# A post-norm Mamba and mixture-of-experts layer: the combine stage in the experts' block, four buffers, uneven blocks

### What does this kernel compute?

```python
D_MODEL, D_INNER, NHEADS, E, TOP_K, I = 256, 512, 8, 16, 4, 176
# u: (4, 1024, 256) float32
def reference(...):
    x = u
    x = _layernorm(x + mamba(x))      # in-projection, convolution, state-space scan, out-projection
    x = _layernorm(x + moe(x))        # shared expert + 4 of 16 experts
    return x

def moe(x):
    shared = (silu_and_mul(x @ shared_gate_up_w.T) @ shared_down_w.T) * sigmoid(x @ sgate_w.T)
    topk_w, topk_ids = top_k(softmax(x @ gate_w.T), 4)
    for e in range(16):
        coef = sum(where(topk_ids == e, topk_w, 0), -1)
        acc += (silu_and_mul(x @ w13[e].T) @ w2[e].T) * coef[:, None]
    return shared + acc
```

### Which lines change?

The combine is built as programs of the five engines and appended to the experts' programs in the same block, so that no meeting of all engines lies between them. SyncE waits for the last scatter to each table and then issues the loads; GpSimd no longer waits for them at its end. The sums, the small values and the result rows get four buffers instead of two, with the waits and the store semaphores to match. The 8 blocks of 4 tiles become 10 blocks of 2, 2, 4, 4, 4, 4, 4, 4, 2, 2 tiles. The operations on a tile are the same.

```diff
--- before.py
+++ after.py
@@ -121,6 +121,7 @@
         self.scattered = [sem(f"scattered{j}") for j in range(2 * QB)]
         self.acc_out = [sem("acc_out0"), sem("acc_out1")]
         self.padded = sem("padded")
+        self.summed = [sem(f"summed{j}") for j in range(TABLES)]
 
 
 class Programs:
@@ -246,16 +247,19 @@
         plan = Plan(nc, kept, keep, kept.sem)
         scan = mamba(nc, kept, plan, uT, u, w_in, conv_w, conv_b, dt_bias, a_log, d_skip, norm_w, w_out, gate, up, down)
         rows, weights = experts(nc, kept, plan, up, down)
+        last = combine(nc, kept, out)
         with nc.Block() as block:
             @block.sync
             def _(sp):
                 scan.sync(sp, weights)
                 rows.sync(sp)
+                last.sync(sp)
 
             @block.gpsimd
             def _(pool):
                 scan.gpsimd(pool)
                 rows.gpsimd(pool)
+                last.gpsimd(pool)
 
             @block.tensor
             def _(pe):
@@ -266,12 +270,13 @@
             def _(act):
                 scan.scalar(act, weights)
                 rows.scalar(act)
+                last.scalar(act)
 
             @block.vector
             def _(dve):
                 scan.vector(dve, weights)
                 rows.vector(dve)
-        combine(nc, kept, out)
+                last.vector(dve)
 
 
 def until(eng, sem, count):
@@ -1421,7 +1426,7 @@
         hlo_ready = sem("hlo_ready")
         d_made = sem("d_made")
         yo_ready = sem("yo_ready")
-        scattered = [sem(f"scattered{j}_e") for j in range(TABLES)]
+        scattered = kept.summed
 
         def loads(t):
 
@@ -1488,9 +1493,6 @@
                 pool.indirect_dma_start(
                     kept.sums[t % TABLES], bass.IndirectOffsetOnAxis(ap=y_row[:, r:r + 1].bitcast(U32), axis=0),
                     yo[:, t % YO], None, compute_op=ALU.add).then_inc(scattered[t % TABLES], 16)
-            for j in range(TABLES):
-                pool.wait_ge(scattered[j], primed(len(range(j, TILES, TABLES)) * 16))
-
         def tensor(pe):
             pe.wait_ge(kept.place_ready, 1)
             pe.wait_ge(table_ready, 3)
@@ -1653,24 +1655,24 @@
 
 def combine(nc, kept, out):
 
-    TB = 4
-    NB = NC // TB
+
+    PARTS = [2, 2] + [4] * ((NC - 8) // 4) + [2, 2]
+    FIRST = [sum(PARTS[:i]) for i in range(len(PARTS))]
+    NB, TB = len(PARTS), max(PARTS)
+    IN, OUT = 4, 4
     with ExitStack() as ctx:
         def sb(name, shape, dt=F32):
             return ctx.enter_context(nc.sbuf_tensor(name, shape, dt))
 
-        def sem(name):
-            return ctx.enter_context(nc.semaphore(name))
-
-        IN = 4
+        sem = kept.sem
         ys = sb("ys", [P, IN, TABLES, TB, DM])
-        sm = sb("sm", [P, 2, TB, DM])
-        bst = sb("bst_c", [P, 2, TB, 6])
-        mv = sb("mv_c", [P, 2, TB, 2])
-        vare = sb("vare_c", [P, 2, TB])
-        rstd = sb("rstd_c", [P, 2, TB])
-        shift = sb("shift", [P, 2, TB])
-        res = sb("res_c", [P, 2, TB, DM])
+        sm = sb("sm", [P, OUT, TB, DM])
+        bst = sb("bst_c", [P, OUT, TB, 6])
+        mv = sb("mv_c", [P, OUT, TB, 2])
+        vare = sb("vare_c", [P, OUT, TB])
+        rstd = sb("rstd_c", [P, OUT, TB])
+        shift = sb("shift", [P, OUT, TB])
+        res = sb("res_c", [P, OUT, TB, DM])
 
         ys_in = [sem(f"ys_in{j}") for j in range(IN)]
         pair_ready = sem("pair_ready")
@@ -1680,78 +1682,82 @@
         std_ready = sem("std_ready_c")
         shift_ready = sem("shift_ready")
         res_ready = sem("res_ready_c")
-        written = [sem("written0"), sem("written1")]
+        written = [sem(f"written{j}") for j in range(OUT)]
 
         def block_rows(t, i):
 
-            n = TB * P
-            return t[i * n:(i + 1) * n, :].rearrange("(p j) d -> p j d", p=P)
-
-        with nc.Block() as block:
-            @block.sync
-            def _(sp):
-                for i in range(NB):
-                    if i >= IN:
-                        sp.wait_ge(sum_ready, i - IN + 1)
-                    for j in range(TABLES):
-                        sp.dma_start(ys[:, i % IN, j], block_rows(kept.sums[j], i)).then_inc(ys_in[i % IN], 16)
-                for j in range(2):
-                    sp.wait_ge(written[j], NB // 2 * 16)
-
-            @block.vector
-            def _(dve):
-                def stats(i):
-                    y = ys[:, i % IN]
-                    dve.wait_ge(ys_in[i % IN], (i // IN + 1) * 16 * TABLES)
-                    dve.tensor_tensor(y[:, 0], y[:, 0], y[:, 1], ALU.add).then_inc(pair_ready, 1)
-                    if i >= 2:
-                        dve.wait_ge(res_ready, i - 1)
-                    dve.wait_ge(pair_ready, i + 1)
-                    dve.tensor_tensor(sm[:, i % 2], y[:, 0], y[:, 2], ALU.add).then_inc(sum_ready, 1)
-                    dve.wait_ge(sum_ready, i + 1)
-                    for j in range(TB):
-                        s = dve.bn_stats(bst[:, i % 2, j], sm[:, i % 2, j])
-                    s.then_inc(stats_ready, 1)
-                    dve.wait_ge(stats_ready, 2 * i + 1)
-                    for j in range(TB):
-                        s = dve.bn_aggr(mv[:, i % 2, j], bst[:, i % 2, j])
-                    s.then_inc(stats_ready, 1)
-                    dve.wait_ge(stats_ready, 2 * i + 2)
-                    dve.tensor_scalar(vare[:, i % 2], mv[:, i % 2, :, 1], EPS, None, ALU.add).then_inc(var_ready, 1)
-
-                def finish(i):
-
-                    dve.wait_ge(std_ready, i + 1)
-                    dve.scalar_tensor_tensor(shift[:, i % 2], mv[:, i % 2, :, 0], -1.0, rstd[:, i % 2], ALU.mult,
-                                             ALU.mult).then_inc(shift_ready, 1)
-
-                for i in range(NB):
-                    stats(i)
-                    if i:
-                        finish(i - 1)
-                finish(NB - 1)
-
-            @block.gpsimd
-            def _(pool):
-                for i in range(NB):
-                    if i >= 2:
-                        pool.wait_ge(res_ready, i - 1)
-                    pool.wait_ge(var_ready, i + 1)
-                    pool.tensor_tensor(rstd[:, i % 2], vare[:, i % 2], kept.half[:].to_broadcast([P, TB]),
-                                       ALU.pow).then_inc(std_ready, 1)
-
-            @block.scalar
-            def _(act):
-                for i in range(NB):
-                    act.wait_ge(shift_ready, i + 1)
-                    if i >= 2:
-                        act.wait_ge(written[i % 2], i // 2 * 16)
-                    for j in range(TB):
-                        r = act.activation(res[:, i % 2, j], sm[:, i % 2, j], ACT.Identity, bias=shift[:, i % 2, j:j + 1],
-                                           scale=rstd[:, i % 2, j:j + 1])
-                    r.then_inc(res_ready, 1)
-                    act.wait_ge(res_ready, i + 1)
-                    act.dma_start(block_rows(out, i), res[:, i % 2]).then_inc(written[i % 2], 16)
+            a, n = FIRST[i] * P, PARTS[i] * P
+            return t[a:a + n, :].rearrange("(p j) d -> p j d", p=P)
+
+        def sync(sp):
+            for j in range(TABLES):
+                sp.wait_ge(kept.summed[j], primed(len(range(j, TILES, TABLES)) * 16))
+            for i in range(NB):
+                if i >= IN:
+                    sp.wait_ge(sum_ready, i - IN + 1)
+                for j in range(TABLES):
+                    sp.dma_start(ys[:, i % IN, j, 0:PARTS[i]], block_rows(kept.sums[j], i)).then_inc(ys_in[i % IN], 16)
+            for j in range(OUT):
+                sp.wait_ge(written[j], len(range(j, NB, OUT)) * 16)
+
+        def vector(dve):
+            def stats(i):
+                n, k = PARTS[i], i % OUT
+                y = ys[:, i % IN, :, 0:n]
+                dve.wait_ge(ys_in[i % IN], (i // IN + 1) * 16 * TABLES)
+                for j in range(1, TABLES - 1):
+                    dve.tensor_tensor(y[:, 0], y[:, 0], y[:, j], ALU.add).then_inc(pair_ready, 1)
+                    dve.wait_ge(pair_ready, i * (TABLES - 2) + j)
+                if i >= OUT:
+                    dve.wait_ge(res_ready, i - OUT + 1)
+                dve.tensor_tensor(sm[:, k, 0:n], y[:, 0], y[:, TABLES - 1], ALU.add).then_inc(sum_ready, 1)
+                dve.wait_ge(sum_ready, i + 1)
+                for j in range(n):
+                    s = dve.bn_stats(bst[:, k, j], sm[:, k, j])
+                s.then_inc(stats_ready, 1)
+                dve.wait_ge(stats_ready, 2 * i + 1)
+                for j in range(n):
+                    s = dve.bn_aggr(mv[:, k, j], bst[:, k, j])
+                s.then_inc(stats_ready, 1)
+                dve.wait_ge(stats_ready, 2 * i + 2)
+                dve.tensor_scalar(vare[:, k, 0:n], mv[:, k, 0:n, 1], EPS, None, ALU.add).then_inc(var_ready, 1)
+
+            def finish(i):
+
+                n, k = PARTS[i], i % OUT
+                dve.wait_ge(std_ready, i + 1)
```

(32 more changed lines are left out.)

### What does the profiler show before the change?

How to read it: one execution, slowest core, us unless ns; L and a number is a source line. 1 busy time by engine, 2 the same in 40 slices (tenths; PEclk the granted TensorE clock), 3 DMA queues, 4 the chain that set the end, 5 groups by cost and what they waited for, 6 DMA issues and landing times. The chain is left out here.

```text
span 1118.0 us, 20249 instructions
## 1 busy us (share of the span) xinstructions
PE 963.8 (86%) x5908; PEld 833.6 (75%) x5908; DVE 748.1 (67%) x2207; ACT 593.5 (53%) x1341; POOL 561.0 (50%) x491
## 2 busy tenths in 40 slices
PE   5278999999999999999999998858999999999500
PEld 4256788788887788887777776657999999999500
DVE  4458678778688677788678755567655555555365
ACT  4355545646546455466365433447666666666323
POOL 0022322635535435545355456646777777777622
PEclk9589899999999899999899989879999999999855
DMA  5000180211111210111111334836787877877595
GB/s 187 22 28 5 56 285 12 77 50 34 49 35 36 74 53 35 49 34 45 42 34 55 111 112 152 266 87 100 128 130 124 132 128 126 132 126 129 63 394 206
DMA packets 84432, 110.25 MB, mean 99 GB/s; under 512 B 12073, under 2 KB 70377, under 8 KB 84201
## 3 DMA queue, kind: packets, MB, share of 16 engines
q0 software_dynamic: 26832, 36.13, 19.8%
q1 hardware_dynamic: 56345, 68.65, 19.4%
q10 hardware_dynamic: 1152, 4.19, 0.9%
HBM read 53.08 MB, written 55.59 MB: 97 GB/s over the span
## 5 line engine op out<-in xcount | busy, mean ns | idle before, releaser
L1488 POOL DMA_INDIRECT sums<-yo,y_row x143 | 225.3, 1575 | 96.9 <-ACT yo L1584 62.0
L1501 PE MATMUL bank<-we,xT 128*128 x858 | 158.3, 334 | 4.8 <-DVE we L1454 4.2
L667 POOL DMA_INDIRECT x_rows<-x,sloti x128 | 140.9, 1101 | 36.5 <-issue 29.3
L1501 PEld LDWEIGHTS bank<-we,xT 128*128 128x128 f32 x858 | 138.6, 191 | 6.3 <-issue 6.2
L708 PE MATMUL bank<-x1T,sup 128*128 128x256 f32 x704 | 124.8, 300 | 3.4 <-DVE hf L1213 3.3
L698 POOL TENSOR_TENSOR rstd<-vare,half 128x1 f32<-128x1 f32 x32 | 17.9, 559 | 190.8 <-DVE vare L1334 190.8
L949 ACT ACTIVATE gs<-bank 128x256 f32<-128x256 f32 x80 | 30.7, 383 | 156.0 <-PE bank L710 155.6
L1501 PE MATMUL bank<-we,hTe 88*128 x858 | 112.5, 280 | 0.7 <-ACT hTe L1570 0.7
L708 PEld LDWEIGHTS bank<-x1T,sup 128*128 128x128 f32 x704 | 101.8, 195 | 10.8 <-DVE hf L1213 5.2
L1501 PEld LDWEIGHTS bank<-we,hTe 88*128 88x128 f32 x858 | 109.0, 189 | 1.0 <-issue 1.0
L1610 DVE TENSOR_TENSOR xT<-bank,xT 128x256 fp32r<-128x256 f32 x143 | 54.3, 420 | 79.1 <-ACT xT L1564 79.1
(11 more groups left out here) (216 smaller groups left out, 2158.5 us busy)
## 6 DMA issues: line engine op xcount, KB each, us to landing
xr<-x_rows SPq DMA_DIRECT2D x143, 132.5 KB, 3.0
ys<-sums SPq DMA_DIRECT2D x24, 512.0 KB, 10.4
sums<-padrow SPq DMA_DIRECT2D x2, 4096.0 KB
raw_e<-in_up SPq DMA_DIRECT2D x16, 352.0 KB
uTb<-in_uT SPq DMA_DIRECT2D x8, 512.0 KB, 4.1
ut<-in_u SPq DMA_DIRECT2D x32, 128.0 KB, 2.0
sums<-acc SPq DMA_DIRECT2D x32, 128.0 KB, 1.7
out_dram<-res_c ACTq DMA_DIRECT2D x8, 512.0 KB, 3.5
```

The costliest lines, as they stand in the source:

```text
L667: pool.indirect_dma_start(kept.x_rows, bass.IndirectOffsetOnAxis(ap=sloti[:, m % SLOTS, j:j + 1].bitcast(U32), axis=0), x1[:, m % SLOTS], ...
L1488: pool.indirect_dma_start(kept.sums[t % TABLES], bass.IndirectOffsetOnAxis(ap=y_row[:, r:r + 1].bitcast(U32), axis=0), yo[:, t % YO], None ...
L1501: return pe.matmul(out, x[:, a, j * P:(j + 1) * P], we[0:rows].rearrange("p a e n -> p (a e n)")[:, bass.ds(at_col + ((1 - b) * NE * W + j ...
```

### What were the times without the change?

| what | value |
|---|---|
| median of 3 runs | 1110.37 us (1109.01 to 1110.78) |
| profiled execution: own time, span | 1120.09 us, 1118.0 us |
| busy over the span | PE 86%, DVE 67%, ACT 53%, POOL 50% |
| combine's loads ys<-sums | 24 of 512.0 KB, median 10.4 us to landing |
| combine's stores out_dram<-res_c | 8 of 512.0 KB, median 3.5 us to landing |

### What was predicted before the run?

VectorE, with its waits, bounds the combine until full transfer engines set the pace after a few blocks. Gains of 12.2 us, less 0.6 and 0.8, give 10.8 us: forecast 1099.5 us, range 1096 to 1103, faster 0.95.

### Did it help?

Faster: a run takes 0.9% less time than it did.

With the change the kernel takes 1103.32 us (median of 7 runs, 1098.69 to 1107.06), against 1111.37 us for the kernel before in the same comparison (1109.01 to 1115.17). The ratio is 0.991, 95% interval 0.9881 to 0.9938. Applied to the 1110.37 us from which the forecast was made, that is 1100.4 us, close to the forecast 1099.5 and inside its range; the median itself, 1103.32, is 0.3 us above the range's top.

The account below looks back on a forecast made before the run.

Parts of the forecast that it names:

- The gap between the blocks: Between the last scatter's bytes and the combine's loads: SyncE waits for the scatters itself, saving 2.6 of 3.0 us.
- The first block's smaller load: At the combine's start: half the bytes, 0.79 MB less at 416 GB/s, let VectorE begin 1.9 us sooner.
- VectorE's waits for the sum buffer: Inside VectorE's 41.9 us: four sum buffers remove six waits for ScalarE, 6.0 us together.
- The two added blocks: In the combine: two more blocks add about 0.3 us of small operations each, costing 0.6 us.
- The end: After the last variance: smaller last ScalarE groups and a half-size store save about 1.7 us, GpSimd's power coming in between.
- The transfers that take over: Mid-combine: VectorE catches up with the loads after a few blocks, full transfer engines set the pace, costing 0.8 us.
- The strongest way to the other side: Combine transfers: 2 KB pieces and closer stores slow full queues by a quarter, eating the whole gain; about 1112 us.

### Why was the prediction right?

The forecast was a gain of 10.8 us, all of it in the combine stage. Counted from the start of the last scatter to the end of the execution, the stage went from 63.62 to 53.11 us, a gain of 10.51. **The main cause is the pair of sum and row buffers that became four**: in a kernel with four buffers, the shared block and the eight even blocks of before, VectorE's way from its first sum to its last variance went from 41.91 to 36.44 us, 5.5 of the 10.5 us. The shared block is worth 3.0 us, the uneven blocks (smaller first and last ones) 1.9. The waits that went were all for the sum buffer; the sums, the small values and the result rows got their buffers together, and none was tried alone. These figures come from one profiled execution of each kernel.

The steps of the prediction, one by one:

- *The gap between the blocks, 2.6 us expected.* Behind the last scatter's bytes all transfer engines were empty for 3.0 us until the combine's loads were issued. With SyncE waiting on the scatters itself, the first load moved from 6.72 to 3.75 us behind the last scatter's start: 2.97 us. The combine put back alone into a block of its own put the first load back to 6.76 us and the end 3.48 us later. In the kernel before SyncE waited at the block's end for the other engines; in the changed one its wait ends with the scatter's transfer. How the 3.0 us split between GpSimd's wait and the meeting of the engines was not tried.

- *The first block's smaller load, 1.9 us expected.* VectorE begins 5.56 us behind the first load instead of 7.16: 1.60 us. This stretch is the least certain: four kernels with the small first block took 4.29 to 6.20 us for it, 5.2 in the mean, and two with even blocks 6.96 and 7.16. What makes it vary was not tried.

- *VectorE's waits for the sum buffer, 6.0 us expected.* They are gone: no wait for ScalarE is left. With two buffers and the rest of the change kept they came back as six waits of 1.07 to 1.61 us, 7.5 us in all, and the stage took 7.95 us longer. VectorE's chain, and not the transfers, sets the pace as long as these waits are there: in the kernel before the transfer engines had fallen to 131 GB/s by 1100 to 1104 us, with VectorE's last variance still 6 us off.

```profile
1100.00:1104.00 4.00, 0.00 (x0) 0.00 (x0) 2.96 (x6) 1.37 (x3) 1.26 (x1) 0.50 0.32 131
```

- *The two added blocks, 0.6 us of cost expected.* This term was sized too small. Four blocks of two tiles took 2.60, 2.74, 2.66 and 2.68 us on VectorE, 10.7 us, where two blocks of four take 9.0 (4.52 each): 1.6 us. The prediction counted only the operations whose time hardly depends on the size. But every operation has a fixed part: the addition of 512 elements per partition took 0.69 us, that of 1024 took 1.23, so two halves cost 0.15 us more than a whole, for each of two additions in each pair of halves, and the statistics add to it. The Trainium skill, "VectorE: DVE Perf Modes", in its section on the TRN2 errata, gives (N + 151)/0.96 ns for such an addition of N elements, with 691 ns for 512; worked out as an estimate from that page, 1024 would take 1224 ns. The trace agrees with both, 0.69 and 1.22 to 1.23 us.

- *The end, 1.7 us expected.* From the last variance to the end are 5.29 us instead of 7.83: 2.54 us. ScalarE's two last groups took 1.09 us each instead of 2.07, which is 1.96 us, and from the issue of the half-size last store to the end are 2.5 us instead of 3.1. The prediction took less, on the ground that GpSimd's power comes in between. It doesn't: the last power and the shift behind it run beside ScalarE's group before the last, in both kernels. In the kernel before the power ended at 1111.32, ScalarE's group at 1112.34:

```profile
1110.27 2.07 ACT L1750 ACTIVATE res_c<-sm,shift,rstd_c 128x256 f32<-128x256 f32 x4 [3.42 <-DVE shift L1725]
1110.31 1.01 POOL L1740 TENSOR_TENSOR rstd_c<-vare_c,half 128x4 f32<-128x4 f32 x1 [3.57 <-DVE vare_c L1720]
```

With the change they ended at 1097.15 and 1097.50. This term was sized too small by 0.8 us, and the cost of the added blocks by 1.0; that the two nearly cancel is luck.

- *The transfers that take over, 0.8 us of cost expected.* They hardly do: VectorE waited once more for loads, 0.57 us, and one block started 0.15 us late. But they stand just behind. The transfer engines are full at 415 and 416 GB/s in the middle of the stage, and when one of VectorE's two additions was left out, 10.1 us of work (that part of the sum was then missing), VectorE waited 9.9 us for loads, not 0.57, and the stage gained 1.33 us. In that run the last block's loads were there 40.2 us behind the first load's issue; with the change VectorE comes to them after 41.4 us. So the prediction saw the right limit, but it is not reached: the prediction let the transfers set the pace after a few blocks, and VectorE, slowed by the half blocks, still sets it.

- *The strongest way to the other side, full queues slowed by a quarter through smaller pieces.* It did not happen. In the last 7 us with full queues, when the loads of the two last, half-size blocks are at the end of the queue, the rate is 405 and then 409 GB/s, against 415 and 416 in the middle of the stage. The Trainium skill, "Perfetto Trace Analysis", section "DMA Optimizations", puts the significant overhead at DMAs below 2 KB, and says that going from 2 KB to 4 KB or 8 KB can improve the throughput much; it doesn't say whether it means a whole transfer or its pieces. The half-size loads here are transfers of 256 KB in pieces of 2 KB, and with them in the queue, beside stores, the trace shows a loss of at most 3%.

In sum: 2.97 + 1.60 + 2.54 at the two ends, and 41.91 - 38.51 = 3.40 in between (6.0 from the waits, less 1.6 for the half blocks, 0.7 for loads, and 0.3 that no row assigns) give 10.51 us. The whole time moved by a ratio of 0.991 (0.9881 to 0.9938), which is 10.0 us of 1110.37 with an interval of 6.9 to 13.2. The stages ahead vary from one execution to the next by about as much as the change is worth: in the profiled executions the last scatter starts anywhere from 1045.3 to 1054.4 us, with the same instructions ahead of it. The shift lies ahead of the experts' stage: its first scatter starts at 739.8 to 749.0 us, and from there to the last scatter all six profiled executions take 304.2 to 305.7. The granted TensorE clock goes with it: of the seven runs of the changed kernel the shortest, 1098.69 us, had a mean granted clock of 0.934 of the full 2.4 GHz and the longest, 1107.06 us, one of 0.927. Which of the two drives the other was not tried.

One thing was not foreseen: the parts depend on each other. With four buffers the uneven blocks bring 1.89 us net (55.00 to 53.11). With two buffers they seem to bring nothing: the kernel with the shared block, uneven blocks and two buffers took 61.06 us from the last scatter, and the kernel before, less the 2.97 us of the shared block, would take 60.65 as an estimate. The difference is as small as that between two executions of the same programs, 0.5 us. There the half blocks at the end had only 0.69 us of addition to cover 2.07 us of ScalarE's work on a block of four, and the waits grew from 1.0 to 1.61 us.

### What carries over to other kernels?

Read a short last stage from its own start, and split it at the places where another engine begins; the whole time of two executions can differ by more than the change is worth. A short wait that repeats in each block on the engine of the longest chain is worth nearly its sum, here 5.5 us of 6.0, as long as the next limit, here the full transfer engines, leaves room; bytes by the measured rate tell how much. Smaller blocks at the two ends shorten the fill and the drain, but price their fixed part per operation from two measured sizes, and give them the buffers first, since a small block covers less of its neighbour's work.

### What was not expected of the hardware?

The end of one block and the start of the next cost 3.0 us with all transfer engines empty, and nothing behind it made that up. Leaving out 10.1 us of work on the busiest engine gained 1.33 us: counted from the first load's issue, VectorE comes to the last block after 41.4 us, and with the faster VectorE its loads were there after 40.2, so the two limits were already within a few per cent of each other.
